# A fused 16-graph network on one core: attention scores as 96-row bfloat16 matmuls in place of paired 48-row float32r ones

## The chip, the cores and the metric

The kernel runs on one core of a Trainium2 chip. The metric is the device time of one execution in microseconds (us). Five engines work side by side, each through its own list of instructions in order: TensorE (PE, matmul; its weight loads are shown as PEld), VectorE (DVE), ScalarE (ACT), GpSimd (POOL) and SyncE (SP, which here only issues DMAs). They wait for one another by semaphores. Before the change three runs took 1428.31 to 1432.04 us, median 1431.29 us.

## The reference

Sixteen graphs of 512 nodes with 128 features go through four residual layers. The third is the one that the change touches: attention with 8 heads of 16 features, whose scores get the logarithm of the adjacency added before the softmax.

```python
h = relu(layernorm(x)); x = x + prelu(adj @ (h @ W) + bias)                      # layer 0
h = relu(layernorm(x)); x = x + softplus(xn @ W_self + (L @ xn) @ W_neigh)       # layer 1, xn: h normalised, L: Laplacian
h = relu(layernorm(x))                                                           # layer 2
q, k, v = heads(h @ Wq.T), heads(h @ Wk.T), heads(h @ Wv.T)
attn = softmax(einsum('bhqd,bhkd->bhqk', q, k) / sqrt(16) + log(adj + 1e-6))
x = x + (attn @ v) @ Wo.T + bo
h = relu(layernorm(x))                                                           # layer 3
x = x + gru(conv17(relu(bn(conv1(h)))), exp(-dist(h)) * adj @ msg(h), h)
```

The weights of q and k are large, so the scores need more than the precision of one bfloat16 product.

## The kernel before, in words

**Pipeline.** The 16 graphs run through a software pipeline of five stages: `head` (load of x, first normalisation), `front` (layers 0 and 1, and q, k and v), `att` (the scores and the softmax), `newest_tail` and `late` (projection, layer 3, store). One iteration works on five graphs, one in each stage, so there are 20 iterations. Within an iteration the work of every engine is laid out in 100 slots: the tables SLOT and STEPS say in which slot a step stands, an engine walks the slots from 0 to 99 and issues what is due in each, att first, then head and front, then the tails. A slot is no time: it only sets the order on one engine. Between engines the semaphores alone decide. A slot of 100 or more is issued in the next iteration, for the late graph. Iterations 0 to 5 and 16 to 19 are written out; iterations 6 to 15 are five turns of a hardware loop whose body holds two iterations (line 154), and there the semaphore counts and addresses come from registers.

**Scores.** q and k of a graph, in p_f (a PSUM bank each), are split into a high and a low part: ACT copies the bank to a float32r part (lines 954 and 957), DVE subtracts that from the bank (lines 749 and 755). SP writes the parts to DRAM (line 476) and loads them back stacked (line 486): each head's 16 features appear three times, as high with high, high with low and low with high, so a score is one matmul over 48 rows. Two heads lie in the two halves of the 128 partitions, so that the matmuls e = 0 and e = 1 of a pair use different rows of the array.

Twice per graph all scores are made. First `max_scores` (line 1041, 16 steps of one pair) for the maxima: the pair fills the two banks of p_max, DVE reduces each (`take_max`, line 639), and the next step waits for its bank. After 8 steps TensorE turns the 16 columns of maxima (line 1086), DVE splits them into two rows (`split_max`, lines 647 and 649), and SP sends these into the free rows of q_st (line 467). Then `exp_scores` (line 1050, 16 steps): transposed scores less the maximum, in the two banks of p_exp; ACT takes the exponential (line 878), DVE multiplies by the adjacency (`probs`, line 657), and `use_probs` multiplies with the values (line 1062): two matmuls per step into 32 rows of p_out each, even steps into rows 0 to 63, odd steps into rows 64 to 127.

**Around it.** The names in the rows below: `p_f<-ident,f_h` is a turn (transpose) of the normalised rows in front; `p_exp<-ident,o_T` turns the attention's output for the tail; then come its normalisation on DVE (line 768), `p_exp<-ident,y` (turned back, line 1165), the copy y_T on ACT (line 969) and the projection `p_exp<-wt,y_T` (line 1169). `p_out<-t_hT,w_gru`, `p_conv<-nmp_T,w_gru` and the like are the gates of the GRU (line 1220), p_conv<-conv_h, conv_l the 17-tap convolution in three products (lines 1188 to 1190). For the last gate before an iteration's end, TensorE waits for the convolution's result to pass DVE (line 833) and ACT (line 1004).

## Time and profile before

| | us |
|---|---|
| median of the three runs (1428.31 to 1432.04) | 1431.29 |
| the profiled execution, its own time | 1431.31 |
| its span, first to last instruction | 1429.5 |
| TensorE busy | 1269.3 (89%) |
| VectorE busy | 1020.0 (71%) |
| ScalarE busy | 775.0 (54%) |
| GpSimd busy | 333.9 (23%) |
| mean granted TensorE clock | 0.936 of full |

A steady iteration takes about 80 us. Busy shares are means over stretches with different limits, so the prediction reads one undisturbed iteration in parts. Its start is taken at the first turn of f_h on TensorE (318.90 us) and its end at the next one (398.63 us).

### The profile page before, as it was taken

What the parts mean: (1) busy time and instruction counts of PE and PEld (TensorE: products, weight loads), DVE (VectorE), ACT (ScalarE), POOL (GpSimd) and SP (SyncE); (2) the same over time, 40 slices, a digit from 0 to 9 for tenths busy, and PEclk for the clock granted to TensorE, in tenths of its full rate; (3) what the DMA queues carried; (4) which work ended last, traced back from release to release, by engine and by line L of the source; (5) the groups of instructions that cost most, each with busy time, mean ns of one, the idle gap of its engine ahead of it and who ended that gap; (6) DMA issues with size and microseconds to landing.
All of it is one profiled execution on the core that took longest, in us unless ns stands there. A gap on an engine that the chain in (4) does not pass through costs nothing.

```text
span 1429.5 us, 19563 instructions
## 1 busy us (share of the span) xinstructions
PE 1269.3 (89%) x5760; PEld 695.6 (49%) x5776; DVE 1020.0 (71%) x2377; ACT 775.0 (54%) x1489; POOL 333.9 (23%) x341
## 2 busy tenths in 40 slices
PE   2447899998999999899989989998999989998976
PEld 2333454645555553545545454555555454544443
DVE  1246687878878776877778787787878787876651
ACT  2315466575747554574756556574756656572432
POOL 4103031313214041312304131321404131310101
PEclk8666899999999999999999999999999999998889
DMA  4140505051230506032150606023050504121100
GB/s 114 39 72 2 140 2 140 8 102 47 58 84 32 118 9 141 8 73 68 43 105 8 139 8 139 9 56 84 31 118 8 139 8 105 37 61 44 38 8 7
DMA packets 65560, 87.72 MB, mean 61 GB/s; under 512 B 6608, under 2 KB 28624, under 8 KB 65488
## 3 DMA queue, kind: packets, MB, share of 16 engines
q1 hardware_dynamic: 65488, 86.94, 25.6%
q8 instruction: 23, 0.38, 0.1%
q14 instruction: 49, 0.40, 0.1%
HBM read 65.42 MB, written 20.97 MB: 60 GB/s over the span
## 4 chain that ended last, share of the span: by engine, by line
PE 69%; DVE 15%; issue 6%; ACT 3%; POOL 3%; DMA 2%; SPq 1%; DVEq 0%; POOLq 0%; ACTq 0%
PE p_out L1062 9%; PE p_exp L1050 8%; PE p_max L1041 7%; PE p_conv L1188 6%; PE p_conv L1220 5%; PE p_f L1138 5%; DVE maxes L639 5%; PE p_out L1220 4%; PE p_conv L1189 4%; PE p_conv L1190 4%; PE p_out L1213 4%; PE p_f L1130 2%; DMA k_st<-k_dram 2%; PE p_exp L1033 2%; DVE f_stat L622 1%
## 5 line engine op out<-in xcount | busy, mean ns | idle before, releaser
L639 DVE TENSOR_REDUCE maxes<-p_max 128x1 f32<-128x512 f32 x512 | 328.9, 685 | 152.8 <-PE p_max L1041 149.3
L878 ACT ACTIVATE pr<-p_exp 128x512 f32<-128x512 f32 x512 | 278.0, 595 | 161.9 <-PE p_exp L1050 148.1
L657 DVE SCALAR_TENSOR_TENSOR pr<-adj_T,pr 128x1024 f32<-128x1024 f32 x256 | 306.6, 1229 | 34.7 <-ACT pr L878 34.0
L1041 PE MATMUL p_max<-k_st,q_st 48*128 48x512 f32 x512 | 171.9, 509 | 62.6 <-DVE maxes L639 38.3
L1062 PE MATMUL p_out<-pr,vals 128*32 128x512 f32 x1024 | 177.6, 607 | 1.1 <-DVE pr L657 1.1
L1050 PE MATMUL p_exp<-q_st,k_st 50*128 50x512 f32 x512 | 148.8, 508 | 5.5 <-ACT pr L878 5.5
L1041 PEld LDWEIGHTS p_max<-k_st,q_st 48*128 48x128 f32 x512 | 71.2, 192 | 156.2 <-DVE maxes L639 97.1
L546 POOL TENSOR_SCALAR f_var<-f_mom 128x4 f32<-128x4 f32 x64 | 37.7, 589 | 466.3 <-DVE f_mom L626 466.3
L1188 PE MATMUL p_conv<-conv_h,w_conv2h 128*128 128x512 f32 x272 | 141.1, 519 | 1.8 <-DVE conv_l L786 0.5
L546 POOL TENSOR_SCALAR t_var<-t_mom 128x4 f32<-128x4 f32 x16 | 7.2, 452 | 529.8 <-DVE t_mom L626 529.8
L1050 PEld LDWEIGHTS p_exp<-q_st,k_st 50*128 50x128 f32 x512 | 60.9, 187 | 134.6 <-ACT pr L878 68.3
L1189 PE MATMUL p_conv<-conv_h,w_conv2l 128*128 128x512 f32 x272 | 114.9, 422 | 0.0
L1190 PE MATMUL p_conv<-conv_l,w_conv2h 128*128 128x512 f32 x272 | 114.5, 421 | 0.0
L589 POOL TENSOR_TENSOR near<-near,mask_T 128x512 f32<-128x512 f32 x64 | 80.3, 1276 | 50.2 <-ACT near L997 50.2
L1188 PEld LDWEIGHTS p_conv<-conv_h,w_conv2h 128*128 128x128 f32 x272 | 55.7, 205 | 55.1 <-issue 39.8
L549 POOL TENSOR_TENSOR f_rstd<-f_var,half_pow 128x4 f32<-128x4 f32 x64 | 76.7, 1198 | 10.3 <-POOL f_var L546 6.6
L870 ACT ACTIVATE f_h<-x,f_shift,f_rstd 128x128 f32<-128x128 f32 x128 | 52.8, 486 | 47.7 <-DVE f_shift L632 47.7
L1138 PE MATMUL p_f<-u_scaled,adj_T 128*128 128x128 f32 x512 | 71.2, 289 | 1.7 <-ACT u_scaled L931 1.7
L1119 PE MATMUL p_f<-seq,adj_T 128*128 128x129 f32 x512 | 68.0, 287 | 4.7 <-ACT seq L907 4.7
L1138 PEld LDWEIGHTS p_f<-u_scaled,adj_T 128*128 128x128 f32 x512 | 62.4, 196 | 15.3 <-issue 12.6
L1119 PEld LDWEIGHTS p_f<-seq,adj_T 128*128 128x128 f32 x512 | 62.1, 198 | 13.5 <-issue 6.9
L1189 PEld LDWEIGHTS p_conv<-conv_h,w_conv2l 128*128 128x128 f32 x272 | 56.1, 206 | 13.1 <-issue 7.2
(171 smaller groups left out, 1911.2 us busy)
## 6 DMA issues: line engine op xcount, KB each, us to landing
adj_T<-adj_t SPq DMA_DIRECT2D x16, 1024.0 KB, 5.4
mask_T<-adj_t SPq DMA_DIRECT2D x16, 1024.0 KB, 7.7
q_st<-q_dram SPq DMA_DIRECT2D x96, 128.0 KB, 4.2
k_st<-k_dram SPq DMA_DIRECT2D x96, 128.0 KB, 6.8
q_dram<-q_part SPq DMA_DIRECT2D x32, 256.0 KB, 2.1
k_dram<-k_part SPq DMA_DIRECT2D x32, 256.0 KB, 2.2
x_in<-x SPq DMA_DIRECT2D x16, 256.0 KB, 7.2
out<-x SPq DMA_DIRECT2D x16, 256.0 KB, 2.3
```

Of the source, the lines that this page charges most:

```text
L639: dve.tensor_reduce(maxes[:, pair // 2, e, pair % 2, qb:qb + 1], p_max[:, e, :], AX.X, ALU.max).then_inc(s_mx, 1)
L657: dve.scalar_tensor_tensor(out=pr[:, r, :, :], in0=adj_T[:, att.par, t, :].unsqueeze(1).to_broadcast([P, 2, N]), scalar=ADJ_EPS, in1=pr[:, ...
L878: act.activation(pr[:, k % RING, b, :], p_exp[:, b, :], ACT.Exp).then_inc(s_e, 1)
L1041: pe.matmul(p_max[:, e, :], q_st[rows_, att.par, pair, qb * P:qb * P + P], k_st[rows_, att.par, pair, :], start=True, stop=True).then_inc( ...
L1050: pe.matmul(p_exp[:, e, :], k_st[rows_, att.par, pair, t * P:t * P + P], q_st[rows_, att.par, pair, :], start=True, stop=True).then_inc(s_ ...
L1062: last = pe.matmul(p_out[HW * j:HW * j + HW, :], vals[:, att.par, t, h, :], pr[:, k % RING, b, :], start=(t == 0), stop=(t == NT - 1), ski ...
L1119: last = pe.matmul(p_f4[:, i, 0:D + 1], adj_T[:, front.par, t, i * P:i * P + P], seq[:, t, :], start=(t == 0), stop=(t == NT - 1))
L1138: last = pe.matmul(p_f[:, 0, i * P:i * P + P], adj_T[:, front.par, t, i * P:i * P + P], u_scaled[:, t, :], start=(t == 0), stop=(t == NT - 1))
L1188: pe.matmul(p_conv[:, :], w_conv2h[:, k, :], conv_h[:, k:k + N], start=(k == 0), stop=False)
L1189: pe.matmul(p_conv[:, :], w_conv2l[:, k, :], conv_h[:, k:k + N], start=False, stop=False)
L1190: mm = pe.matmul(p_conv[:, :], w_conv2h[:, k, :], conv_l[:, k:k + N], start=False, stop=(k == TAPS - 1))
L1220: last = pe.matmul(dst, w_gru[:, k, cols * D:cols * D + D], rhs[:, :], start=(n == 0), stop=(n == len(rows_in) - 1))
```

## The change

Three things are changed at once.

1. Scores. q and k are split into three bfloat16 parts; a head's 16 features appear six times (parts 0-0, 0-1, 1-0, 0-2, 2-0, 1-1), so a score is a matmul over 96 rows, and the maximum takes three rows. Heads no longer share the partitions: each of the two matmuls of a step uses the array's full width. The split is made by six ACT copies (three for q, three for k) and four TensorE matmuls per graph that subtract the last part from the bank (a product with minus identity in bfloat16, added in place). The factor 1/4 of q goes into the weights once. The maxima are split by five DVE operations where there were two, and sent in three DMAs where there were four. The parts are written to DRAM by one DMA each for q and k (384 KB) where there were two each (256 KB), and loaded by 12 DMAs of 128 KB as before, in rows of 1 KB where there were 2 KB.
2. The loop over iterations 6 to 15 is written out.
3. Both tables of slots are new.

```diff
-Q_PARTS = [0, 0, 1]
-K_PARTS = [0, 1, 0]
+Q_PARTS = [0, 0, 1, 0, 2, 1]
+K_PARTS = [0, 1, 0, 2, 0, 1]
...
-    use=(70, 73, 74, 81, 82, 82, 84, 85, 88, 88, 97, 97, 98, 98, 99, 99),
+    use=(67, 67, 73, 73, 79, 81, 85, 85, 94, 96, 99, 99, 99, 99, 99, 99),
...
 def pipeline(eng, iteration):
-    peeled = 6
-    for i in range(peeled):
-        iteration(*[Graph(i - k) if i >= k else None for k in range(5)])
-    with eng.Fori(0, (B - peeled) // 2) as turn:
-        iteration(*graphs(Graph(peeled, turn)))
-        iteration(*graphs(Graph(peeled + 1, turn)))
-    for i in range(B, B + 4):
-        iteration(*[Graph(i - k) if i - k < B else None for k in range(5)])
+    for i in range(B + DEPTH - 1):
+        iteration(*[Graph(i - k) if 0 <= i - k < B else None for k in range(DEPTH)])
...
-        q_part = sb("q_part", [P, 2, N], F32R)
-        q_st = sb("q_st", [P, 2, PAIRS, N], F32R)
+        q_part = sb("q_part", [P, 3, N], BF16)
+        q_st = sb("q_st", [P, 2, HEADS, N], BF16)
...
+                nm, part = neg_max[:, group, :], max_part[:, group, :, :]
+                dve.tensor_scalar(nm, p_max[0:16, 0, 0:P], -1.0, None, ALU.mult).then_inc(s_mpart, 1)
+                dve.tensor_copy(part[:, 0, :], nm).then_inc(s_mpart, 1)
+                dve.tensor_tensor(nm, nm, part[:, 0, :], ALU.subtract).then_inc(s_mpart, 1)
+                dve.tensor_copy(part[:, 1, :], nm).then_inc(s_mpart, 1)
+                dve.tensor_tensor(part[:, 2, :], nm, part[:, 1, :], ALU.subtract).then_inc(s_mpart, 1)
...
-                        if slot == SLOT["qsplit"]:
-                            dve.scalar_tensor_tensor(out=q_part[:, 1, :], in0=p_f[:, 1, :], scalar=HD ** -0.5,
-                                                     in1=q_part[:, 0, :].bitcast(F32), op0=ALU.mult, op1=ALU.subtract
+                        for j in due(slot, "qpart"):
+                            act.wait_ge(s_qp, front.count(3, j + 1))
+                            act.activation(q_part[:, j, :], p_f[:, 1, :], ACT.Copy).then_inc(s_qs, 1)
+                        for j in due(slot, "kpart"):
+                            act.wait_ge(s_kp, front.count(3, j + 1))
+                            act.activation(k_part[:, j, :], p_f[:, 0, :], ACT.Copy).then_inc(s_ks, 1)
...
             def max_scores(att, k):
-                pair, qb = k // NT, k % NT
-                for e in range(2):
-                    rows_ = slice(HALF * e, HALF * e + SCORE_ROWS)
-                    pe.matmul(p_max[:, e, :], q_st[rows_, att.par, pair, qb * P:qb * P + P],
-                              k_st[rows_, att.par, pair, :], start=True, stop=True).then_inc(s_mp, 1)
+                h, half = k // 2, k % 2
+                for b in range(2):
+                    qb = 2 * half + b
+                    pe.matmul(p_max[:, b, :], q_st[0:SCORE_ROWS, att.par, h, qb * P:qb * P + P],
+                                     k_st[0:SCORE_ROWS, att.par, h, :], start=True, stop=True).then_inc(s_mp, 1)
...
+                        for j in due(slot, "qrest"):
+                            pe.wait_ge(s_qs, front.count(3, j + 1))
+                            pe.matmul(p_f[:, 1, :], minus_b[:, :], q_part[:, j, :], start=False, stop=True,
+                                      skip_group_check=True).then_inc(s_qp, 1)
+                        for j in due(slot, "krest"):
+                            pe.wait_ge(s_ks, front.count(3, j + 1))
+                            pe.matmul(p_f[:, 0, :], minus_b[:, :], k_part[:, j, :], start=False, stop=True,
+                                      skip_group_check=True).then_inc(s_kp, 1)
```

What the new tables move is shown on TensorE at three places. All six pieces are of written-out iterations. In the pieces, x2 or x4 counts equal instructions that follow one another; the lines of the changed kernel are its own (L989 turns, L997 `max_scores`, L1005 `exp_scores`, L1018 `use_probs`, L1067 and L1075 the products of layer 0, L1112 and L1116 the new subtractions, L1188 the gates).

The start of an iteration on TensorE, before:

```order
L1033 MATMUL p_f<-ident,f_h 128x128 x4
L1041 MATMUL p_max<-k_st,q_st 128x512 x2
L1033 MATMUL p_exp<-ident,o_T 128x128 x8
L1041 MATMUL p_max<-k_st,q_st 128x512 x2
L1220 MATMUL p_out<-t_hT,w_gru 128x512
L1220 MATMUL p_out<-nmp_T,w_gru 128x512
L1220 MATMUL p_out<-xconv_T,w_gru 128x512
L1041 MATMUL p_max<-k_st,q_st 128x512 x2
L1033 MATMUL p_exp<-ident,y 128x128 x4
L1220 MATMUL p_out<-t_hT,w_gru 128x512
L1041 MATMUL p_max<-k_st,q_st 128x512 x2
L1220 MATMUL p_conv<-nmp_T,w_gru 128x512
```

The same place in the changed kernel:

```order
L989 MATMUL p_f<-ident,f_h 128x128 x4
L1188 MATMUL p_out<-t_hT,w_gru 128x512
L1188 MATMUL p_out<-nmp_T,w_gru 128x512
L1188 MATMUL p_out<-xconv_T,w_gru 128x512
L997 MATMUL p_max<-k_st,q_st 128x512 x2
L989 MATMUL p_exp<-ident,o_T 128x128 x8
L997 MATMUL p_max<-k_st,q_st 128x512 x2
L1188 MATMUL p_out<-t_hT,w_gru 128x512
L997 MATMUL p_max<-k_st,q_st 128x512 x2
L1188 MATMUL p_conv<-nmp_T,w_gru 128x512
L1188 MATMUL p_conv<-xconv_T,w_gru 128x512
L1067 MATMUL p_f<-wt,f_hT 128x128 x4
```

The gate r (`p_out<-t_hT,w_gru` and the two after it) now stands ahead of the iteration's first `max_scores`, where one such step and the eight turns of o_T stood ahead of it; the turn of y has moved behind the fourth step.

The product of q and k on TensorE and what follows, before:

```order
L1190 MATMUL p_conv<-conv_l,w_conv2h 128x512
L1050 MATMUL p_exp<-q_st,k_st 128x512 x2
L1148 MATMUL p_f<-f_hT,wt 128x512
L1149 MATMUL p_f<-f_hT,wt 128x512
L1188 MATMUL p_conv<-conv_h,w_conv2h 128x512
L1189 MATMUL p_conv<-conv_h,w_conv2l 128x512
L1190 MATMUL p_conv<-conv_l,w_conv2h 128x512
L1062 MATMUL p_out<-pr,vals 32x512 x2
L1050 MATMUL p_exp<-q_st,k_st 128x512 x2
L1062 MATMUL p_out<-pr,vals 32x512 x4
```

The same place in the changed kernel:

```order
L1005 MATMUL p_exp<-q_st,k_st 128x512 x2
L1107 MATMUL p_f<-f_hT,wt 128x512
L1108 MATMUL p_f<-f_hT,wt 128x512
L1005 MATMUL p_exp<-q_st,k_st 128x512 x2
L1112 MATMUL p_f<-q_part,minus_b 128x512
L1018 MATMUL p_out<-pr,vals 32x512 x4
L1005 MATMUL p_exp<-q_st,k_st 128x512 x2
L1116 MATMUL p_f<-k_part,minus_b 128x512
L1112 MATMUL p_f<-q_part,minus_b 128x512
L1156 MATMUL p_conv<-conv_h,w_conv2h 128x512
L1157 MATMUL p_conv<-conv_h,w_conv2l 128x512
L1158 MATMUL p_conv<-conv_l,w_conv2h 128x512
```

The four subtractions stand between steps of `exp_scores`, and `use_probs` stands in runs of four matmuls (two steps), where single steps stood between others.

The end of an iteration on TensorE, before:

```order
L1050 MATMUL p_exp<-q_st,k_st 128x512 x2
L1062 MATMUL p_out<-pr,vals 32x512 x4
L1050 MATMUL p_exp<-q_st,k_st 128x512 x2
L1153 MATMUL p_f<-wt,f_hT 128x128 x4
L1050 MATMUL p_exp<-q_st,k_st 128x512 x2
L1220 MATMUL p_conv<-t_hT,w_gru 128x512
L1220 MATMUL p_conv<-nmp_T,w_gru 128x512
L1220 MATMUL p_conv<-xconv_T,w_gru 128x512
L1050 MATMUL p_exp<-q_st,k_st 128x512 x2
L1062 MATMUL p_out<-pr,vals 32x512 x12
```

The same place in the changed kernel:

```order
L1121 MATMUL p_f<-wt,f_hT 128x128 x4
L1005 MATMUL p_exp<-q_st,k_st 128x512 x2
L1156 MATMUL p_conv<-conv_h,w_conv2h 128x512
L1157 MATMUL p_conv<-conv_h,w_conv2l 128x512
L1158 MATMUL p_conv<-conv_l,w_conv2h 128x512
L1005 MATMUL p_exp<-q_st,k_st 128x512 x2
L1018 MATMUL p_out<-pr,vals 32x512 x4
L1188 MATMUL p_conv<-t_hT,w_gru 128x512
L1188 MATMUL p_conv<-nmp_T,w_gru 128x512
L1188 MATMUL p_conv<-xconv_T,w_gru 128x512
L1005 MATMUL p_exp<-q_st,k_st 128x512 x4
L1018 MATMUL p_out<-pr,vals 32x512 x12
```

The last tap of the convolution now stands right ahead of the gate z (one `exp_scores` and four `use_probs` between them), and the last two steps of `exp_scores` both stand behind that gate.

## Rows read from the trace of the kernel before

**Rows 1.** Windows, both parts of one iteration; columns named by the first row.
```profile
core 0: us, PE busy (x) PEld busy (x) DVE busy (x) ACT busy (x) POOL busy (x), PEclk, DMA share, GB/s
318.90:349.70 30.80, 26.80 (x139) 17.36 (x137) 25.61 (x86) 12.69 (x28) 5.66 (x8) 1.00 0.21 75
349.70:398.60 48.90, 48.61 (x223) 23.60 (x224) 37.83 (x62) 35.48 (x66) 14.73 (x13) 1.00 0.34 65
```

**Rows 2.** Chain of waits that ended last: start us, us, what.
```profile
208.79 2.77 PE p_out L1213 x6
...
448.22 2.77 PE p_out L1213 x6
...
557.85 5.98 issue
...
1048.42 4.11 issue
...
1180.87 2.77 PE p_out L1213 x6
```

**Rows 3.** Timeline of TensorE, end of an iteration: start us, us, what, [idle before].
```profile
371.92 1.05 PE L1062 MATMUL p_out<-pr,vals 128*32 128x512 f32 x4
372.90 0.82 PE L1050 MATMUL p_exp<-q_st,k_st 50*128 50x512 f32 x2
...
375.66 1.06 PE L1062 MATMUL p_out<-pr,vals 128*32 128x512 f32 x8
376.65 0.66 PE L1033 MATMUL p_f<-ident,f_h 128*128 128x128 f32 x4
...
387.58 0.40 PE L1189 MATMUL p_conv<-conv_h,w_conv2l 128*128 128x512 f32 x1
387.81 0.40 PE L1190 MATMUL p_conv<-conv_l,w_conv2h 128*128 128x512 f32 x1
388.14 0.51 PE L1050 MATMUL p_exp<-q_st,k_st 50*128 50x512 f32 x2
388.58 1.06 PE L1062 MATMUL p_out<-pr,vals 128*32 128x512 f32 x8
```

**Rows 4.** Timeline of TensorE, the distance matmuls in bfloat16 in another iteration.
```profile
680.50 0.61 PE L1205 MATMUL p_exp<-dr_T,dl_T 128*128 128x512 bf16 x2
680.94 1.89 PE L1130 MATMUL p_f<-w_lap,f_hT 128*128 128x256 f32 x8
```

**Rows 5.** Timeline of TensorE, the start of the same iteration.
```profile
318.90 0.66 PE L1033 MATMUL p_f<-ident,f_h 128*128 128x128 f32 x4
319.91 0.50 PE L1041 MATMUL p_max<-k_st,q_st 48*128 48x512 f32 x2 [0.35 <-issue]
...
322.17 1.13 PE L1220 MATMUL p_out<-t_hT,w_gru 128*128 128x512 f32 x2
...
324.94 0.50 PE L1041 MATMUL p_max<-k_st,q_st 48*128 48x512 f32 x2
```

**Rows 6.** Timeline of VectorE, that iteration: third and fourth step of maxima, split of the maxima.
```profile
325.47 1.29 DVE L639 TENSOR_REDUCE maxes<-p_max 128x1 f32<-128x512 f32 x2 [1.52 <-PE p_max L1041]
327.38 1.29 DVE L639 TENSOR_REDUCE maxes<-p_max 128x1 f32<-128x512 f32 x2 [0.62 <-PE p_max L1041]
...
349.10 0.28 DVE L647 TENSOR_SCALAR max_part<-p_max 16x128 fp32r<-16x128 f32 x1
```

**Rows 7.** Timeline of ScalarE in that iteration: the copy of q, and the convolution's last pass.
```profile
379.55 0.60 ACT L954 ACTIVATE q_part<-p_f 128x512 fp32r<-128x512 f32 x1
...
389.71 0.72 ACT L1004 ACTIVATE xconv_T<-xconv_T,bn_shift 128x512 f32<-128x512 f32 x1
```

**Rows 8.** DMA issues of the page: what, count, KB each, us to landing.
```profile
k_st<-k_dram SPq DMA_DIRECT2D x96, 128.0 KB, 6.8
```

**Rows 9.** Timeline of SP, loading of the stacked parts in that iteration.
```profile
386.11 2.97 SPq L486 DMA_DIRECT2D q_st<-q_dram  x6
389.20 2.91 SPq L486 DMA_DIRECT2D k_st<-k_dram  x6
```

More of the change, by code:

```diff
@@ L500, in iteration @@
-                    for half in range(2):
-                        stack(k_dram, k_st, K_PARTS, half, s_kd, s_kst)
+                    wait_alone(sp, s_qs, front.count(3, 3), s_passed_sp)
+                    sp.dma_start(q_dram[front.par].rearrange("a p n -> p a n"), q_part[:, :, :]).then_inc(s_qd, 16)
+                    wait_alone(sp, s_ks, front.count(3, 3), s_passed_sp)
+                    sp.dma_start(k_dram[front.par].rearrange("a p n -> p a n"), k_part[:, :, :]).then_inc(s_kd, 16)
+                    wait_alone(sp, s_ep, (front - 2).count(2 * EXPS, 2 * EXPS), s_passed_sp)
@@ new lines, in iteration @@
+                    wait_alone(sp, s_qd, front.count(16, 16), s_passed_sp)
+                    for s, part in enumerate(Q_PARTS):
+                        sp.dma_start(q_st[HD * s:HD * s + HD, front.par, :, :],
+                                     q_dram[front.par, part].rearrange("(h d) n -> d h n", d=HD)
+                                     ).then_inc(s_qst[front.par], 16)
+                    wait_alone(sp, s_kd, front.count(16, 16), s_passed_sp)
+                    for s, part in enumerate(K_PARTS):
+                        sp.dma_start(k_st[HD * s:HD * s + HD, front.par, :, :],
+                                     k_dram[front.par, part].rearrange("(h d) n -> d h n", d=HD)
+                                     ).then_inc(s_kst[front.par], 16)
@@ L525, in set_late_constants @@
                 pool.wait_ge(s_late_const, 3)
-                for e in range(2):
-                    at = HALF * e + HALF // 2
-                    pool.memset(k_st[at:at + HALF // 2, :, :, :].bitcast(F32), 1.0).then_inc(s_late_const, 1)
-                pool.wait_ge(s_late_const, 5)
+                pool.memset(k_st[SCORE_ROWS:P, :, :, :], 1.0).then_inc(s_late_const, 1)
+                pool.wait_ge(s_late_const, 4)
                 pool.memset(conv_h[:, :].bitcast(F32), 0.0).then_inc(s_late_const, 1)
@@ L1104, in iteration @@
                             pe.wait_ge(s_fh, front.count(3, 1))
-                            wait(pe, s_ks, front.count(2))
+                            wait(pe, s_ks, front.count(3))
                             wait(pe, s_v, front.count(1))
```

219 lines of the change are left out of this document (91 added, 128 removed).

## The prediction

> **What bounds the kernel now.** I read the windows first. One undisturbed iteration, cut where TensorE begins the second half of the maxima, has two parts with different limits [rows 1]. In the first part (30.80 us) TensorE is busy 26.80 us and VectorE 25.61 us: neither is full, each waits for the other, since VectorE's reductions free the banks for the next step. In the second part (48.90 us) TensorE is busy 48.61 us, while VectorE has 37.83 and ScalarE 35.48: there TensorE's own list is the time. Granted clock is 1.00 in both, so none of this is a slow clock.
>
> The chain of waits, read next, gives the price of the loop [rows 2]. The same instruction, the first products of the messages, comes in the chain once per iteration: from 208.79 to 448.22 us there are three written-out iterations, 79.81 us each; from 448.22 to 1180.87 us nine that lie in the loop, 81.41 us each. At every second iteration the chain has a stretch of "issue", four in all, the first 5.98 and the last 4.11 us, where TensorE waits for nothing that the profile shows. They stand where the body begins anew.
>
> The timelines of TensorE, VectorE, ScalarE and SP came last; their rows price the parts below.
>
> **The loop.** 81.41 - 79.81 = 1.60 us for each of ten iterations is 16.0 us. Some of it may be the place of these iterations rather than the loop, so I take -15. Bounds: -8 (half of it) and -20 (four stretches of about 5 us in the chain).
>
> **The score matmuls.** The two of a pair start together and give way to the next instruction after 0.44 us (388.14 to 388.58). The product ahead of them takes 0.33 us to give way (387.81 to 388.14), where its neighbour took 0.23 (387.58 to 387.81), so a pair costs 0.44 + 0.10 = 0.54 us [rows 3]. The trace has full-width bfloat16 matmuls of the same 512 columns in the distances: two of them give way after 0.44 us [rows 4]. If the 0.10 ahead goes too, a step gains 0.10 us; if not, nothing; if each of the two shows such a gap of its own, it loses 0.10. I take -0.07, nearest to the distance row. In the second part stand 8 steps of maxima and 16 of exponentials: 24 x -0.07 = -1.7 us (bounds -2.4 and +2.4). The 8 steps in the first part gain nothing, as TensorE waits there.
>
> On packing, the Trainium skill ("TensorE: Matmul & The Clock Gate", Part 3) says that matmuls in disjoint row groups run at the same time, with a speed-up of 3.07 for four. The trace agrees that the pair starts together. By that rule the second matmul of a pair was nearly free, and serial ones would cost a matmul more; that is a rival below.
>
> **use_probs.** Two matmuls give way after 0.98 us (371.92 to 372.90) and four after 0.99 us (375.66 to 376.65) [rows 3]. An iteration had four runs of two, three of four and one of twelve; it now has five runs of four and the same twelve. 4 x 0.98 + 3 x 0.99 = 6.89 becomes 5 x 0.99 = 4.95: -1.9 us (bounds -2.0 and 0).
>
> **The four subtractions.** Each is a full-width bfloat16 product, 0.22 us: +0.9 us of TensorE's list. The wait of each is for a copy of 0.60 us on ScalarE [rows 7]; VectorE loses two subtractions in a part where it is not the limit.
>
> **New waits in the second part.** Two, both by order. (1) The gate z needs the last tap of the convolution to pass VectorE and ScalarE. In the row this took from 387.81 to 389.71 + 0.72 = 390.43, so 2.62 us [rows 3, 7]; between the tap and the gate there now stands only one step of exponentials and four use_probs, 0.44 + 0.99 us, besides the tap's own 0.23: TensorE stands for 1.0 us, and behind the gate z stand the last two steps of exp_scores, the last use_probs and the next iteration. (2) Those last two steps follow each other, so the second waits for an exponential, and the subtractions meet ScalarE between exponentials: 0.4 us together. ScalarE gets four more copies, 35.48 + 4 x 0.60 = 37.9 of some 48 us, so it is no limit on average, though the last third of the part has most of its queue. I take +1.4 us; bounds 0 (all covered) and +3 (each of the four subtractions waits a whole 0.60 more).
>
> The second part sums to -1.7 - 1.9 + 0.9 + 1.4 = -1.3 us.
>
> **The first part.** The gate r, 324.94 - 322.17 = 2.77 us with its three products, now stands ahead of the first maxima step, which came 1.01 us after the iteration's start [rows 5]. VectorE thus starts its chain 2.77 us later. It had idled 1.52 and 0.62 us before its third and fourth steps [rows 6]; those gaps should close, as their matmuls come sooner after one another: 2.77 - 2.14 = +0.6. The split of the maxima is five operations where there were two, 0.28 us each [rows 6], three more are +0.84; the next step on TensorE needs only the first of them, but VectorE's next reduction stands behind all five. I count half: +0.4. Together +1.0 us; bounds 0 and 2.77 + 0.84 = +3.6.
>
> What the later first step pays back: the stacked k lands 6.8 us after its issue [rows 8], the last issue ends at 389.20 + 2.91 = 392.11, so at 398.9, just ahead of the next iteration's first maxima (about 1.0 us after 398.63) [rows 1, 9]. The split now ends later by two copies and two subtractions; the 2.77 us cover that, and I count no gain and no loss. The loads have the same bytes in rows of 1 KB instead of 2 KB. The Trainium skill ("SBUF — State Buffer", Door 1: The DMA port swizzle) has the rate hang on how many ports the partitions reach, and a load here fills 16 partitions before and after; by it the time stays. No run here shows 1 KB rows yet.
>
> **Start and end.** The first graphs have no other graph's work as cover. There the split of q and k costs two more copies and two subtractions less one VectorE operation, and the splits of the maxima 0.84 us each: +3 us (bounds 0 and +6).
>
> **Sum.** Per iteration -1.3 + 1.0 = -0.3 us; with 15 full ones -4.5. Against the profiled execution's 1431.3 us (the median of the runs is 1431.29, so no correction): 1431.3 - 15 - 4.5 + 3 = 1414.8, say 1415 us. A single microsecond per iteration is 15 us in the end, which is why the range is wide.
>
> **Rivals.**
> (A) The second part stays TensorE's and the new waits are covered. For it: TensorE 48.61 of 48.90 us there [rows 1]. Against it: the gate z has 1.4 us of cover for a 2.6 us chain. Second part -2.7, first part +0.4: 15 x -2.3 = -35, so 1431.3 - 15 - 35 + 3 = 1384 us. Chance 0.20.
> (B) The order costs what the loop gave: the new waits come to +2.5 and the rest holds, +0.8 per iteration: 1431.3 - 15 + 12 + 3 = 1431 us. Chance 0.13. In it the change does what it says, and nothing is left of it.
> (C) Slower, by one mechanism: the first maxima step behind the gate r. If VectorE's chain runs without a gap from its first reduction to the split, the late start is passed on whole: +3.6 in the first part, and as the soft-plus, the last normalisation of front and the product of q and k follow from that chain, the second part can't use its gain (-0.8 is left): 15 x 2.8 = +42, so 1431.3 - 15 + 42 + 3 = 1461 us. It decides from the point where the gaps of 1.52 and 0.62 us come back, or the same idle time opens elsewhere. Against it: VectorE is busy only 25.61 of 30.80 us [rows 1]. Chance 0.20.
> (D) The loads go by rows and not by bytes: twice as many rows, twice the time from the first issue at 386.11 to 398.9, so +12.8 us, less the 2.77: +10 us in each of 15 iterations, 1431.3 - 15 + 150 = 1566 us. Chance 0.04.
> (E) The pair was worth one matmul, by the packing rule above: a step is dearer by 0.22 us, 32 x 0.22 = 7 us per iteration instead of a gain of 1.7: 1414.8 + 15 x 8.7 = 1545 us. Against it: the pair gives way after 0.44 us, not 0.22 [rows 3]. Chance 0.03.
>
> The forecast has 0.40, with a range of its own from 1400 to 1428. The whole range, 1378 to 1458, holds A, B and the forecast and the nearer half of C; D, E and the farther half of C lie outside, about 0.2. A measurement of this kernel tells 0.3%, 4.3 us, from no change. Faster than 1427 us: A, nearly all of the forecast, a little of B, 0.60. Within 0.3%: most of B and the edge of the forecast, 0.12. Slower: C, D, E and the rest of B, 0.28.
>
> **What would show it.** Right: no "issue" stretch of 4 us and more in the chain; two score matmuls giving way after 0.44 us; use_probs always in fours at 0.99 us; the second part of an iteration shorter by about 1.3 us and the first longer by about 1.0. Wrong: TensorE waiting long for k_st at the start (D), score matmuls 0.3 us apart and more (E), VectorE without a gap in the first part and that part over 33 us (C), TensorE idle for over 2 us ahead of the gate z (B).

## The result and the profile after

The changed kernel takes 1371.9 us (1369.0 to 1374.2) where the kernel before takes 1431.7 us: a ratio of 0.9586, 95% interval 0.9561 to 0.9611. The forecast was 1415 us, its range 1378 to 1458: the direction was right, the gain of 60 us was more than three times the 16 forecast, and the time lies 6 us below the range. Of the rivals (A), 1384 us, came nearest.

The windows of one undisturbed iteration of the changed kernel, cut as in [rows 1]:

```profile
core 0: us, PE busy (x) PEld busy (x) DVE busy (x) ACT busy (x) POOL busy (x), PEclk, DMA share, GB/s
467.27:497.74 30.47, 26.57 (x143) 17.58 (x142) 25.13 (x86) 13.84 (x29) 4.86 (x8) 1.00 0.32 87
497.74:543.70 45.96, 44.47 (x229) 22.21 (x226) 37.82 (x67) 36.28 (x68) 13.30 (x13) 1.00 0.31 52
```

The first part is as long as before (30.80 us), the second 2.9 us shorter (48.90). The chain of waits, to be held against [rows 2], has the gate z once per iteration:

```profile
459.66 2.77 PE p_conv L1188 x6
...
1150.23 2.77 PE p_conv L1188 x6
```

These are nine iterations of 76.73 us, where the loop had 81.41 and the written-out part 79.81. The chain has no "issue" of 4 us any more; the longest that is left, 2.90 us, lies in the ramp at 160 us.

How the iteration starts on TensorE, against [rows 5]:

```profile
394.57 0.59 PE L997 MATMUL p_max<-k_st,q_st 96*128 96x512 bf16 x2 [0.72 <-issue]
...
467.27 0.66 PE L989 MATMUL p_f<-ident,f_h 128*128 128x128 f32 x4
468.13 1.10 PE L1188 MATMUL p_out<-t_hT,w_gru 128*128 128x512 f32 x2 [0.20 <-ACT o_T L848]
...
471.07 0.59 PE L997 MATMUL p_max<-k_st,q_st 96*128 96x512 bf16 x2
471.50 1.04 PE L989 MATMUL p_exp<-ident,o_T 128*128 128x128 f32 x8
```

The first maxima come 3.80 us after the turn of f_h (1.01 before). In the iteration ahead of it (first row) TensorE stood 0.72 us behind the gate r, in a wait that the profile gives no engine for. The step waits for the stacked loads there: in ten of twelve iterations of this trace it starts 0.09 us after the last load of k has landed. On VectorE, against [rows 6], the chain then starts late and runs on:

```profile
471.48 2.60 DVE L599 TENSOR_REDUCE maxes<-p_max 128x1 f32<-128x512 f32 x4 [5.25 <-PE p_max L997]
474.00 0.36 DVE L718 RECIPROCAL r_sum<-p_exp 128x16 f32<-128x16 f32 x2
...
476.26 0.68 DVE L793 SCALAR_TENSOR_TENSOR h_n<-t_r,h_n 128x512 f32<-128x512 f32 x1
476.98 0.69 DVE L797 TENSOR_TENSOR h_n<-p_conv,h_n 128x512 f32<-128x512 f32 x1
477.58 1.28 DVE L599 TENSOR_REDUCE maxes<-p_max 128x1 f32<-128x512 f32 x2
```

One wait of 5.25 us stands ahead of everything, and where gaps of 1.52 and 0.62 us were, the gate's own VectorE work (h_n) stands now. The loads, against [rows 8], the page's columns:

```profile
k_st<-k_dram SPq DMA_DIRECT2D x96, 128.0 KB, 8.0
```

8.0 us to landing instead of 6.8. And the end of the iteration on TensorE, against [rows 3], with ScalarE's last pass of the convolution, against [rows 7]:

```profile
533.90 0.39 PE L1158 MATMUL p_conv<-conv_l,w_conv2h 128*128 128x512 f32 x1
534.13 0.69 PE L1005 MATMUL p_exp<-q_st,k_st 99*128 99x512 bf16 x2
535.01 1.06 PE L1018 MATMUL p_out<-pr,vals 128*32 128x512 f32 x8 [0.19 <-ACT o_T L848]
536.01 1.12 PE L1188 MATMUL p_conv<-t_hT,w_gru 128*128 128x512 f32 x2
...
538.69 0.60 PE L1005 MATMUL p_exp<-q_st,k_st 99*128 99x512 bf16 x2
539.82 0.88 PE L1005 MATMUL p_exp<-q_st,k_st 99*128 99x512 bf16 x2 [0.53 <-ACT pr L832]
```

```profile
535.11 0.72 ACT L960 ACTIVATE xconv_T<-xconv_T,bn_shift 128x512 f32<-128x512 f32 x1 [0.24 <-DVE xconv_T L787]
```

The gate z (536.01) starts with no idle time of its own: the last pass is over at 535.83.

### The profile page after: what moved, and what is told of

Same layout as the page of the kernel before. It is cut to its first block, busy times and chain, and to the rows that moved or that the text cites. A ratio compares the mean times of both kernels' runs of the same rounds, so it can differ in the third digit from the quotient of the medians.

```text
span 1372.4 us, 17822 instructions
## 1 busy us (share of the span) xinstructions
PE 1181.4 (86%) x5840; PEld 656.6 (48%) x5840; DVE 1012.6 (74%) x2441; ACT 805.1 (59%) x1553; POOL 301.8 (22%) x342
## 3 DMA queue, kind: packets, MB, share of 16 engines
q1 hardware_dynamic: 82384, 82.61, 28.3%
## 4 chain that ended last, share of the span: by engine, by line
PE 47%; DVE 35%; ACT 8%; issue 5%; DMA 2%; POOL 2%; SPq 1%; POOLq 0%; DVEq 0%; ACTq 0%
DVE maxes L599 13%; PE p_out L1018 7%; PE p_exp L1005 6%; PE p_max L997 4%; PE p_conv L1188 3%; PE p_out L1188 3%; ACT pr L832 3%; PE p_f L1094 3%; PE p_out L1181 3%; DVE f_stat L582 2%; PE p_f L1086 2%; DVE pr L623 2%; PE p_conv L1156 2%; PE p_conv L1157 2%; PE p_conv L1158 2%
## 5 line engine op out<-in xcount | busy, mean ns | idle before, releaser
L997 PE MATMUL p_max<-k_st,q_st 96*128 96x512 bf16 x512 | 175.0, 398 | 51.6 <-DVE maxes L599 30.6
L1005 PE MATMUL p_exp<-q_st,k_st 99*128 99x512 bf16 x512 | 167.8, 386 | 17.6 <-ACT pr L832 14.8
L1018 PE MATMUL p_out<-pr,vals 128*32 128x512 f32 x1024 | 137.6, 613 | 3.0 <-ACT o_T L848 3.0
L1156 PE MATMUL p_conv<-conv_h,w_conv2h 128*128 128x512 f32 x272 | 131.9, 485 | 3.4 <-DVE conv_l L740 3.4
L997 PEld LDWEIGHTS p_max<-k_st,q_st 96*128 96x128 bf16 x512 | 49.0, 99 | 139.3 <-DVE maxes L599 93.9
L1005 PEld LDWEIGHTS p_exp<-q_st,k_st 99*128 99x128 bf16 x512 | 45.9, 98 | 134.2 <-ACT pr L832 101.6
L506 POOL TENSOR_SCALAR f_var<-f_mom 128x4 f32<-128x4 f32 x64 | 26.4, 413 | 291.7 <-DVE f_mom L586 291.7
L549 POOL TENSOR_TENSOR near<-near,mask_T 128x512 f32<-128x512 f32 x64 | 79.5, 1282 | 35.4 <-ACT near L953 35.4
L1075 PE MATMUL p_f<-seq,adj_T 128*128 128x129 f32 x512 | 71.7, 287 | 0.7 <-ACT seq L861 0.7
L1075 PEld LDWEIGHTS p_f<-seq,adj_T 128*128 128x128 f32 x512 | 69.0, 204 | 4.6 <-ACT seq L861 1.7
L509 POOL TENSOR_TENSOR f_rstd<-f_var,half_pow 128x4 f32<-128x4 f32 x64 | 65.9, 1029 | 10.1 <-POOL f_var L506 2.4
L539 POOL TENSOR_TENSOR x2b<-x,row 128x512 f32<-128x512 f32 x16 | 20.5, 1280 | 202.5 <-DVE x L705 202.5
```

Of the source, the lines that this page charges most:

```text
L997: pe.matmul(p_max[:, b, :], q_st[0:SCORE_ROWS, att.par, h, qb * P:qb * P + P], k_st[0:SCORE_ROWS, att.par, h, :], start=True, stop=True).t ...
L1005: pe.matmul(p_exp[:, b, :], k_st[0:SCORE_ROWS + MAX_ROWS, att.par, h, t * P:t * P + P], q_st[0:SCORE_ROWS + MAX_ROWS, att.par, h, :], star ...
L1018: last = pe.matmul(p_out[HW * j:HW * j + HW, :], vals[:, att.par, t, h, :], pr[:, k % RING, b, :], start=(t == 0), stop=(t == NT - 1), ski ...
L1075: last = pe.matmul(p_f4[:, i, 0:D + 1], adj_T[:, front.par, t, i * P:i * P + P], seq[:, t, :], start=(t == 0), stop=(t == NT - 1))
L1156: pe.matmul(p_conv[:, :], w_conv2h[:, k, :], conv_h[:, k:k + N], start=(k == 0), stop=False)
```

## The experiments

All times are medians, beside runs of the kernel before on the same chip. The theory formed from the two traces is that the time of the first part is set by a path that no sum over an engine's list shows. It leads from the product of q and k (late in an iteration) over the split, the write to DRAM and the stacked loads to the first maxima of the next iteration, and from there along VectorE's chain up to the split of the maxima. The rival is the prediction's own reading: lists of TensorE, and gaps that close. The table has medians over twelve iterations of each trace (graphs 2 to 13 in att), in us: both parts; the time from the product of q and k to the start of the iteration (the turn of f_h) and to the first maxima; then VectorE's first reduction after that turn, and its idle time from there to the split.

| kernel | time | first part | second part | qk to turn | qk to maxima | VectorE starts | its idle |
|---|---|---|---|---|---|---|---|
| before | 1431.7 | 31.67 | 48.77 | 20.07 | 20.86 | 1.54 | 3.99 |
| changed | 1371.9 | 30.64 | 45.95 | 18.65 | 22.56 | 4.33 | 1.09 |
| e1 loop written out | 1415.2 | 30.61 | 48.91 | 20.24 | 20.84 | 1.12 | 3.61 |
| e2 + use_probs in fours | 1421.9 | 31.86 | 47.67 | 18.28 | 20.14 | 2.37 | 3.62 |
| e8 + gate r first | 1443.9 | 34.23 | 47.68 | 18.29 | 21.89 | 4.14 | 4.14 |
| e3 new scores, old order | 1527.1 | 39.04 | 48.78 | 21.00 | 28.32 | 7.95 | 5.19 |
| e11 + k split sooner | 1424.6 | 33.16 | 48.40 | 20.62 | 23.10 | 2.89 | 4.29 |
| e4 changed, gate r behind | 1435.7 | 35.17 | 45.95 | 18.65 | 22.73 | 4.61 | 5.37 |
| e7 changed, early maxima | 1437.2 | 31.09 | 50.76 | 23.31 | 22.56 | -0.18 | 5.96 |
| e5 changed, loads in halves | 1370.9 | 31.06 | 45.80 | 18.65 | 22.16 | 3.93 | 1.67 |
| e6 + early maxima | 1373.5 | 31.01 | 46.25 | 19.09 | 18.65 | -0.02 | 5.48 |
| e9 + adjacency sooner | 1347.7 | 29.01 | 46.25 | 19.09 | 18.65 | -0.02 | 3.62 |
| e10 + two steps first | 1360.5 | 30.00 | 46.24 | 19.09 | 18.65 | -0.02 | 4.52 |
| e12 changed, taps back | 1377.9 | 30.51 | 46.53 | 18.65 | 22.44 | 4.20 | 1.09 |

**The loop alone (e1).**

```diff
-    with eng.Fori(0, (B - peeled) // 2) as turn:
-        iteration(*graphs(Graph(peeled, turn)))
-        iteration(*graphs(Graph(peeled + 1, turn)))
+    for i in range(B + 4):
+        iteration(*[Graph(i - k) if 0 <= i - k < B else None for k in range(5)])
```

> The kernel before with the loop written out and nothing else. The prediction's first term: -15 us (-20 to -8), so 1416 us. What the two traces now say: the nine iterations from 478 to 1211 us have first parts of 32.65 us on average where the three written-out ones before them have 30.89, and equal second parts; 1.76 x 10 = -17.6, so 1414 us, with second parts still of 48.8 us and no issue stretch of 4 us in the chain of waits. Rival: those first parts are long by their place or by transfers and not by the loop: 1425 us and more.

1415.2 us (1414.3 to 1417.1), ratio 0.9879 (0.9831 to 0.9928): -15.9 us against the 1431.1 us of the kernel before that ran beside it, all in the first parts, which are now 30.4 to 31.1 us in all twelve iterations. The prediction's first term held.

**use_probs in fours, old order (e2).**

```diff
-    use=(70, 73, 74, 81, 82, 82, 84, 85, 88, 88, 97, 97, 98, 98, 99, 99),
+    use=(70, 70, 76, 76, 82, 82, 84, 84, 88, 88, 97, 97, 98, 98, 99, 99),
```

> As the run with the loop written out, and use_probs in five runs of four matmuls and one of twelve instead of four of two, three of four and one of twelve; scores as before. If TensorE's list is the time of the second part: 2 x 0.98 us less in each of 16 graphs, -1.9 us per iteration, 28 to 31 us below the run with only the loop written out, about 1385 us. Rival: the second part of the changed kernel is shorter by its order and its bfloat16 scores, and here other waits (probabilities not yet ready) take the gap: within 5 us of the run with only the loop written out.

1421.9 us (1410.4 to 1427.4): no gain over e1. TensorE's list did get shorter (second part -1.24 us), and the first part gave it all back. The row of an iteration's first maxima shows where:

```profile
471.49 0.66 PE L1024 MATMUL p_f<-ident,f_h 128*128 128x128 f32 x4
473.80 0.49 PE L1032 MATMUL p_max<-k_st,q_st 48*128 48x512 f32 x2 [1.66 <-issue]
```

The turn comes 1.96 us sooner after the product of q and k, the first maxima only 0.70 us: TensorE arrives and k is not there, for 0.4 to 1.8 us in the twelve iterations. In e1, k had landed 0.1 to 1.7 us ahead of the first maxima (median 0.3), and in three of the twelve iterations they had stood for it.

**The gate r behind the first maxima (e4).**

```diff
-    copyE=44, nmpT=69, xconv=98, xrelu=88, grur=100, gater=110, gruz=97, gatez=105, gruh=103, gateh=122,
+    copyE=44, nmpT=69, xconv=98, xrelu=88, grur=102, gater=110, gruz=97, gatez=105, gruh=103, gateh=122,
```

> The changed kernel with the gate r moved behind the first step of maxima, ahead of the turns of o_T (slot 102 instead of 100). The prediction's step held that the gate in front costs 2.77 us less 2.14 us of closed gaps, +0.6 us per iteration: undone, -9 us, 1363 us. Theory from the trace: the stacked k lands about 3.4 us after the iteration's turn of f_h, when the gate r is just done, so the first maxima can't come sooner; TensorE then stands idle until k is there and does the gate afterwards: 2.0 to 2.8 us more per iteration, 1402 to 1414 us. Rival: the gaps of VectorE simply move and nothing changes: 1372 us within 5.

1435.7 us (1429.4 to 1441.9): 64 us slower than the changed kernel, more than expected. The first maxima come no sooner after the product of q and k (22.73 us, 22.56 in the changed kernel). TensorE stands for k and does the gate afterwards, and VectorE's idle time behind its first reduction rises from 1.09 to 5.37 us:

```profile
395.22 0.66 PE L989 MATMUL p_f<-ident,f_h 128*128 128x128 f32 x4
399.37 0.59 PE L997 MATMUL p_max<-k_st,q_st 96*128 96x512 bf16 x2 [3.49 <-issue]
399.80 1.02 PE L1188 MATMUL p_out<-t_hT,w_gru 128*128 128x512 f32 x2
```

So the gate in front, which the prediction booked as a late start, is what TensorE does while k is under way. What goes beyond the expected 2.0 to 2.8 us per iteration comes with TensorE's clock. Two iterations with the wait have a granted clock of 1.00 and first parts of 33.2 and 33.4 us, 2.5 to 2.8 us above the changed kernel's 30.64. Five have a clock of 0.95 on average over the first part and 34.7 to 35.9 us, four a clock of 0.91 and 36.0 to 36.5 us. In the changed kernel the clock is 1.00 in all twelve.

**The gate r first in the old order (e8).**

```diff
-    xrelu=89, grur=106, gater=99, gruz=95, gatez=98, gruh=109, gateh=110, grun=112, nin=113, nact=114,
+    xrelu=89, grur=100, gater=99, gruz=95, gatez=98, gruh=109, gateh=110, grun=112, nin=113, nact=114,
```

> The kernel before with the loop written out, use_probs in fours, and the gate r moved ahead of the first step of maxima (slot 100 instead of 106); float32 scores. With use_probs in fours alone the second part became 1.25 us shorter, but the first maxima then stood waiting 1 to 2.4 us for the stacked k and 1422 us came out. Theory of the late k: the gate r fills that wait, the first part goes back to about 30.6 us, and the 1.25 us remain: 1415 - 16 x 1.25 = 1395 us (1390 to 1402). The prediction's reading: the gate in front costs 0.6 us per iteration beside what is there: 1422 + 9 = 1431 us.

1443.9 us: my theory of the late k alone fails here, and so does the +0.6 us. The first maxima do not wait (the 21.89 us are filled by turn and gate; k has landed by 20.8), yet the first part has 34.23 us. VectorE's rows show a gap that was only moved, and TensorE's rows what it held:

```profile
404.58 1.29 DVE L630 TENSOR_REDUCE maxes<-p_max 128x1 f32<-128x512 f32 x2 [5.18 <-PE p_max L1032]
...
412.16 1.29 DVE L630 TENSOR_REDUCE maxes<-p_max 128x1 f32<-128x512 f32 x2 [2.58 <-PE p_max L1032]
```

```profile
401.30 1.10 PE L1211 MATMUL p_out<-t_hT,w_gru 128*128 128x512 f32 x2 [0.20 <-ACT o_T L885]
402.23 1.02 PE L1211 MATMUL p_out<-nmp_T,w_gru 128*128 128x512 f32 x2
...
409.69 1.91 PE L1211 MATMUL p_out<-t_hT,w_gru 128*128 128x512 f32 x2
411.54 0.59 PE L1032 MATMUL p_max<-k_st,q_st 48*128 48x512 f32 x2
```

This is the prediction's rival (C) in its mechanism, gaps that come back: 4.14 us of idle time behind a start at 4.14 us. The first part is 3.62 us longer than e1's. That this is the rival's +3.6 is chance: its sum has 0.84 us for a longer split of the maxima, which e8 does not have, and e8 has a slower clock, which the sum does not have. The same product gives way after 0.93 us at 401.30 and after 1.85 us at 409.69, where the granted clock is at the lower of its two levels (0.50). Eleven iterations have a mean clock of 0.90 in the first part and 34.2 to 34.3 us; the twelfth has its full clock at this place and 32.67 us. So the order costs some 2.1 us of the first part over e1's, and the clock the other 1.6. In the changed kernel the gate in front pays, with 1.09 us of VectorE's gaps left; which of the other moves fills them was not run.

**New scores in the old order (e3), and with the k split sooner (e11).** Both have the changed kernel's code with the old tables, and the split placed in them (e3 has the lines with -, e11 those with +):

```diff
-    qpart=(81, 82, 84),
-    kpart=(81, 85, 88),
-    qrest=(82, 83),
-    krest=(84, 87),
+    qpart=(81, 82, 83),
+    kpart=(81, 82, 84),
+    qrest=(81, 83),
+    krest=(82, 83),
```

> The changed kernel's arithmetic (bfloat16 scores in 96 rows, split by copies and subtractions, five operations per split of the maxima, its transfers) and the written-out loop, with the old tables of slots; the copies and subtractions stand at slots 81 to 88, where the old copies were. By the lists: 24 steps of the second part 0.10 us shorter each (-2.4), four subtractions (+0.85), so -1.5 us per iteration against the run with only the loop written out, some 23 us below it, about 1391 us; the prediction's own terms (-1.7 + 0.9 + up to 0.8 for waits, +0.4 for the split) give -0.4 to 0 per iteration, 1408 to 1414 us. Rival: without the new order the subtractions meet ScalarE between exponentials and cost more than the scores give: above 1414 us. What is left between this run and the changed kernel (1372 us) is the order's.

> The changed kernel's arithmetic in the old order as in the run of 1527 us, with the copies and subtractions of the split drawn together (copies of q at slots 81, 82, 83, of k at 81, 82, 84, subtractions at 81, 83 and 82, 83, instead of up to slot 88), so that the last copy of k comes ahead of two pairs of exponentials and not behind them. Theory of the late k: the write of k comes 3.5 to 4.5 us sooner than the 12.8 us after the product of q and k, and every us of it comes off the first part one for one: 3.5 to 4.5 us per iteration, 1455 to 1471 us. Rival: the old order loses its 112 us over the run with the loop written out somewhere else (subtractions, the split of the maxima, 1 KB rows): above 1510 us.

e3 takes 1527.1 us (1526.1 to 1529.0), e11 1424.6 us (1419.9 to 1430.5). Without its order the new arithmetic is 112 us slower than e1. It is the rival's mechanism only in part: the second part is no longer than e1's, the first has 8.4 us more. The write of k is issued 12.8 us after the product of q and k (7.2 in the changed kernel), since the copies queue behind exponentials on ScalarE; e11 takes this to 8.5 us, the first maxima come 5.2 us sooner, and the time falls by 102 us, 6.4 per graph. That is more than one for one, and more than the 56 to 72 us expected. One iteration of e3: TensorE's rows from the product of q and k to the first maxima, SP's write of k, and windows of the wait and of what follows (columns as in the windows above):

```profile
399.79 1.02 PE L1118 MATMUL p_f<-f_hT,wt 128*128 128x512 f32 x2
...
420.79 0.66 PE L1000 MATMUL p_f<-ident,f_h 128*128 128x128 f32 x4
428.14 1.01 PE L1008 MATMUL p_max<-k_st,q_st 96*128 96x512 bf16 x2 [6.70 <-issue]
```

```profile
412.57 0.36 SPq L461 DMA_DIRECT2D k_dram<-k_part  x1
```

```profile
421.40:424.30 2.90, 0.04 (x1) 0.00 (x0) 0.00 (x0) 0.10 (x1) 0.00 (x0) 1.00 1.17 124
424.40:431.00 6.60, 2.86 (x11) 2.15 (x12) 1.39 (x3) 0.00 (x0) 0.00 (x0) 0.51 1.13 272
431.20:437.00 5.80, 5.80 (x20) 2.93 (x19) 3.96 (x9) 2.16 (x4) 0.00 (x0) 0.98 0.34 131
```

The granted clock (the number behind the engines) is 1.00 in the first stretch of the wait and 0.51, the lower level of 1.2 GHz, in the stretch that holds its rest and the work behind it: eight turns of o_T take 1.71 us to give way (428.95 to 430.66, 0.88 in the changed kernel). So the long wait is paid twice, and the mean clock over the first part is 0.83 to 0.87 in e3's iterations and 0.90 to 1.00 in e11's.

**Loads in halves (e5), with an early first step (e6), the early step alone (e7).**

```diff
+                    for g in range(2):
+                        hs = slice(4 * g, 4 * g + 4)
...
+                            sp.dma_start(q_st[HD * s:HD * s + HD, front.par, hs, :],
+                                         q_dram[front.par, part].rearrange("(h d) n -> d h n", d=HD)[:, hs, :]
+                                         ).then_inc(s_qst[front.par][g], 16)
```

```diff
-    max=(2, 3, 4, 7, 17, 28, 31, 35, 40, 44, 45, 46, 48, 51, 55, 60),
-    take=(1, 2, 3, 7, 18, 19, 25, 34, 45, 47, 48, 51, 53, 55, 57, 58),
+    max=(0, 2, 4, 7, 17, 28, 31, 35, 40, 44, 45, 46, 48, 51, 55, 60),
+    take=(0, 2, 3, 7, 18, 19, 25, 34, 45, 47, 48, 51, 53, 55, 57, 58),
```

The first edit (k likewise) is e5's, both are e6's, the second alone is e7's.

> The changed kernel with the stacked loads in two halves of heads: 12 loads of 64 KB for heads 0 to 3 (q, then k), then 12 for heads 4 to 7, and the first maxima wait for the first half alone; tables unchanged. Theory of the late k: in the changed kernel the first maxima come 22.5 us after the product of q and k, of which some 0.7 us is TensorE standing behind the gate r; the first half should be there after some 16 us, so this wait goes and no more, since the gate r still stands in front: -0.3 to -0.7 us per iteration, 1361 to 1367 us. Rival: the 12 further issues of 0.45 us on SP hold up the loads of the adjacency, which come next in its queue: above 1375 us.

> As the loads in halves, and the first step of maxima moved to the very start of the iteration, ahead of the turn of f_h and of the gate r; the second stays behind the gate r. Theory: what bounds the first part is VectorE's chain without a gap from the first reduction (25.9 us), and this starts when k is there; with half of k there in time it starts about 3.5 us earlier, of which some 1.5 come back as a gap before the second step: -1.5 to -3.5 us per iteration, 1320 to 1350 us. Rival: TensorE, with 26.6 us of work in these 31 us, and its waits set the first part: 1361 to 1372 us, as with the halves alone.

> The same early first step of maxima, with the loads of the changed kernel in one piece. Theory of the late k: TensorE reaches this step 18.65 us after the product of q and k and waits there until 22.4 us or later, and the turn of f_h, the gate r and everything else stand behind it: +3.5 to +5 us per iteration, 1425 to 1447 us, like the run with the gate r behind the first step. The prediction's reading of this place (a gate in front is a cost of 0.6 us): 1363 us or less.

1370.9, 1373.5 and 1437.2 us. In e5 the wait for k is gone (the first maxima come 22.15 to 22.16 us after the product in every iteration), but the iterations have 76.1 to 79.5 us, and nothing is won. The pair e6 and e7 is the cleanest test: the order of every engine but SP is the same, only the stacked loads differ, and with them the time by 64 us. Without halves (e7) TensorE reaches the step and waits until 22.56 us after the product. Two of e7's iterations keep a granted clock of 1.00 and have 79.0 and 79.1 us; the others fall to the lower level for a stretch and have 81.0 to 82.5. With halves (e6) TensorE finds k there at 18.65 us, and its best iterations have 75.2 us. Most of e6's are longer, for a reason told beforehand as a rival of e5: SP's further issues and the transfers hold up the adjacency. From the waits of an e6 iteration of 79.3 us (waiter, releaser, us, times, longest):

```profile
ACT soft L870 <- DMA adj_T<-adj_t: 4.0, 1, 4.0
...
PE p_exp L1141 <- ACT y_T L928: 2.6, 1, 2.6
```

ScalarE stands for the adjacency with a column sum, and behind it in its queue stands the copy of y that TensorE needs. In the changed kernel TensorE stands 0.9 us for this copy in most iterations, in e5 0.9 to 3.5 us, which takes back the 0.4 us by which its first maxima come sooner.

**The adjacency out of the way (e9), and a second step in front (e10).**

```diff
-    colsum=(16, 28, 29, 30),
+    colsum=(25, 28, 29, 30),
...
-                if newest_tail:
-                    tail = newest_tail
-                    wait_alone(sp, s_nm, tail.count(NT), s_passed_sp)
...
+                if att:
+                    tail = att
+                    wait_alone(sp, s_nm, tail.count(NT), s_passed_sp)
+                    sp.dma_start(mask_T[:, :, :],
```

e10 also has `outT=1` for `outT=2` and `grur=102` for `grur=100`.

> The loads in halves with the early first step of maxima, and two moves that take the adjacency out of the way: the mask (the same 1 MB of the adjacency for the next graph) is loaded ahead of the write of q instead of right behind the load of adj_T, and ScalarE's first column sum, which stood waiting 4.0 to 5.5 us for adj_T ahead of the copy of y, goes from slot 16 to 25. In the run with halves and the early step the iterations without that wait had 75.3 us, the others 77.2 to 79.3. Theory: the late adjacency was all that ate the gain of the earlier maxima: all iterations at 75.3 us, 1352 us (1347 to 1358). Rival: VectorE's own gaps behind the early step (1.47 and 2.21 us) grow as soon as the adjacency is there, or the mask's transfer now meets the writes of q and k: 1365 to 1372 us.

> As the run with the adjacency sooner, with the turns of o_T and the second step of maxima ahead of the gate r too (the turns at slot 1, the gate r at 102). Theory: VectorE's gap of 2.21 us ahead of its second step closes and the gate's chain comes 1.3 us later: between 0.3 and 0.9 us less per iteration, 5 to 14 us below that run. Rival: VectorE then waits that much longer for the gate's first result (it waited 0.74 us for it already): equal within 3 us, or up to 10 us slower.

e9: 1347.7 us (1344.5 to 1351.9), ratio to before 0.9428 (0.9378 to 0.9479): the fastest kernel here, 24 us below the changed one. Its iterations have 75.2 to 75.7 us. TensorE and VectorE at the start:

```profile
454.40 0.61 PE L1000 MATMUL p_max<-k_st,q_st 96*128 96x512 bf16 x2
454.84 0.60 PE L992 MATMUL p_f<-ident,f_h 128*128 128x128 f32 x4
```

```profile
454.83 1.29 DVE L602 TENSOR_REDUCE maxes<-p_max 128x1 f32<-128x512 f32 x2 [1.47 <-PE p_max L1000]
458.32 1.29 DVE L602 TENSOR_REDUCE maxes<-p_max 128x1 f32<-128x512 f32 x2 [2.21 <-PE p_max L1000]
```

Of the 4.35 us by which VectorE starts sooner than in the changed kernel, 2.5 come back as gaps, 1.6 are kept. TensorE still stands 0.7 us for the copy of y. What the two moves of the adjacency give without the early step was not run. e10 takes 1360.5 us: it cuts the gap of 2.21 us to 0.46 and is 13 us slower than e9, by a little more than its rival said. The gate's chain comes 1.3 us later and opens a gap of 2.56 us ahead of the third step (4.52 us of idle time in all).

**Two taps back (e12).**

```diff
-    conv2=(35, 37, 37, 38, 38, 38, 39, 41, 44, 46, 65, 66, 71, 72, 73, 83, 89),
+    conv2=(35, 37, 37, 38, 38, 41, 41, 41, 44, 46, 65, 66, 71, 72, 73, 83, 89),
```

> The changed kernel with two taps of the convolution (three matmuls of 0.23 us each) moved back from the first part of an iteration, ahead of the ninth step of maxima, to behind it (five there instead of seven; the kernel before had six). Theory of the two limits: the first part hangs on VectorE and on k, so it gets no shorter without the taps; the second hangs on TensorE's list and gets 1.4 us longer, less the 0.3 to 0.8 us that TensorE stands there anyway: +0.6 to +1.4 us per iteration, 1381 to 1394 us. Rival: TensorE's list sets both parts, so that it is all one where a tap stands: 1372 us within 4.

1377.9 us (1376.6 to 1381.1): +6 us, below what was expected but not the rival's nothing. The second part is 0.58 us longer, the first 0.13 shorter. A tap in the first part is covered; one in the second costs 0.3 us here and not its 0.70, as part of it falls where TensorE would stand anyway.

## Why the prediction was wrong

**The loop**: -15 forecast, -15.9 measured by itself. Right.

**The second part**: -1.3 us per iteration forecast, -2.96 against e1 (48.91 to 45.95). The distances from start to start on TensorE, without its idle time, split this up, e1 to the changed kernel:

| | forecast | measured |
|---|---|---|
| use_probs (10.46 to 8.12) | -1.9 | -2.3 |
| scores, with the products next to them | -1.7 | -2.0 |
| four subtractions | +0.9 | +0.8 |
| waits (idle time, 0.19 to 1.49) | +1.4 | +1.3 |
| the tap that left this part | nothing | -0.7 |

The first four held in size. In the scores the steps themselves have -0.8, the taps apart from the one that moved -0.5, all other products -0.7. Two things did not hold. One tap of the convolution moved from the second part into the first, and the prediction put this at nothing: its working followed the order at three places and did not count what crosses the cut between two parts with different limits. The tap is 0.70 us of TensorE's list; by e12 some 0.3 us of it would be time. And the waits were right only as a sum. The 1.0 us at the gate z is 0: the chain from the tap to the end of the last pass took 1.93 us (533.90 to 535.83) and not 2.62, as no pair of exponentials stands ahead of that pass, and use_probs itself waited for o_T. Of the rest, 0.53 us stands between the last two steps, as forecast in kind, and what remains is at other places.

**The first part**: +1.0 us forecast, +0.03 measured (30.61 to 30.64), with one tap more in it. VectorE starts 3.2 us later (2.77 forecast), its idle time falls by 2.5 us (2.14 forecast) and its busy time by 0.3. The term that failed most is the split of the maxima, booked at +0.4 and measured at -0.35: in the kernel before, as in e1, TensorE's next step waited for both operations of the split and came 0.74 us after its start (e1); now it waits for the first of five and comes after 0.39 us.

The step that failed in kind is the gate r: a late start with a refund in closed gaps, beside a landing of k with "no gain and no loss". The prediction put k's landing right at the edge, and that was right for the old order. But then a shorter second part gains no time (e2), and a longer split of q and k is paid in full and more (e3), unless something else fills the time until k lands. The gate r does (e4, e7): moving it back should have gained 0.6 us per iteration by the prediction and cost 64 us in all. So it is no cost but the cover that lets the second part's gain count. In the changed kernel k lands later than forecast, but only by little behind its cover: TensorE would be ready 22.16 us after the product (e5) and starts at 22.56.

**The sum.** Loop -15.9, and (-2.96 + 0.03) x 15 = -44: 1371.2 us by the median of 1431.1 that e1 was run beside, so start and end give about 0 where +3 was booked. The error of 2.6 us per iteration is 39 of the 43 us missed. By the lists, 0.75 of it is the split of the maxima, 0.7 the uncounted tap, 0.4 use_probs, 0.3 the scores, 0.3 VectorE's busy time, the rest small.

**The rivals.** (A) was nearest, by size and not by its reason: the second part gained more than its -2.7 although the new waits stayed. (C) is real as a mechanism, but belongs to the old order (e8). In the changed kernel VectorE's chain does run nearly without a gap, as (C) feared, yet the first part is no longer: the late start took the place of the gaps. (D): landing is 1.2 us later, far from the +12.8 us of loads that go by rows. How much of the 1.2 is the rows' stays open, since e11 has the same 1 KB rows and lands in 6.9 us, e1 with 2 KB rows in 6.4:

```profile
k_st<-k_dram SPq DMA_DIRECT2D x96, 128.0 KB, 6.9
```

```profile
k_st<-k_dram SPq DMA_DIRECT2D x96, 128.0 KB, 6.4
```

By the rule cited for it from the Trainium skill ("SBUF — State Buffer", Door 1: The DMA port swizzle) the time would have stayed; these two runs come within 0.5 us of that. (E): two serial full-width matmuls give way after 0.43 us (471.07 to 471.50), as the packed pair did after 0.44, so the pairing was worth nothing here. By the rule of packing in the Trainium skill ("TensorE: Matmul & The Clock Gate", Part 3) it should have been worth about a matmul per step. The measurement decides: in [rows 3] a full-width tap of 512 columns gives way after 0.23 us, so the pair took as long as two in a row.

**What stays open.** Whether the new order would be as good with the old float32 scores was not tried: e3 to the changed kernel is 155 us, of which e11 gives 102 to the earlier split of q and k, with the clock that goes with it; the other 53 are not split between the gate, VectorE's order and use_probs.

## What to carry to other kernels

In a software pipeline, before you add up lists, follow the longest path that crosses from one iteration into the next (here product, split, DRAM, load, first use) and see how early its consumer may come: with no slack there, a shorter list gained nothing here and a longer path cost more than itself. Such a wait can be filled with independent work put in front of the waiting instruction, but look at what the engine behind loses by it: the same move paid in the new order and cost time in the old one. Read the granted clock of each iteration beside its time, as it fell behind long waits here. Draw the cut between stages with different limits, and count what an edit moves across it.

## What the runs showed of the hardware

Stacked loads of the same bytes in 24 DMAs of 64 KB instead of 12 of 128 KB land far sooner after their issue, with the packets' time falling from 28.3% to 19.0% of the engines' span (page of e5):

```profile
q1 hardware_dynamic: 85456, 82.62, 19.0%
...
k_st<-k_dram SPq DMA_DIRECT2D x192, 64.0 KB, 2.3
```

2.3 us instead of 8.0. The last of them is there only 1.4 us sooner (21.1 us after the product of q and k in e5, 22.5 in the changed kernel, medians), as SP issues one per 0.46 us.

The granted clock fell behind long waits of TensorE (0.51 in e3), and this goes with late k costing more than itself (6.4 us per graph for 5.2). Over 160 to 1200 us the mean clock is 0.93 in e3, 0.97 in e4, e7 and e11, 0.99 in the changed kernel and 1.00 in e9. In e4, after waits of 3.3 to 3.8 us, the first part has 33.2 to 33.4 us in the iterations with a clock of 1.00 and 36.0 to 36.5 us in those with 0.91.
